# A four-layer graph network on one core: another order of the work in the cosine layer, and tile numbers read earlier in the last layer

### Which function is being tuned?

```python
def _L1_gnn_ref(x, adj, beta):
    norm2 = jnp.linalg.norm(x, axis=1, keepdims=True)
    cos = beta[0] * (x @ x.T) / (norm2 @ norm2.T + 1e-07)
    masked = cos + (1.0 - adj) * -1000000000.0
    P = jax.nn.softmax(masked, axis=1)
    return P @ x

def _L3_gnn_ref(x, adj, kernels, att_kernels):
    conv = jnp.einsum('nd,hdf->hnf', x, kernels)
    a_self = jnp.einsum('hnf,hf->hn', conv, att_kernels[:, :F])
    a_neigh = jnp.einsum('hnf,hf->hn', conv, att_kernels[:, F:])
    scores = jax.nn.elu(a_self[:, :, None] + a_neigh[:, None, :], alpha=1.0)
    mask = jnp.exp(adj * NEG_BIG) * NEG_BIG
    p = jax.nn.softmax(scores + mask[None, :, :], axis=-1)
    out = jnp.einsum('hnm,hmf->hnf', p, conv)
    return out.transpose(1, 0, 2).reshape(N, H * F)

h = jnp.maximum(_layernorm(x, axis=-1), 0.0)
x = x + _L0_gnn_ref(h, adj, ...)
h = jnp.maximum(_layernorm(x, axis=-1), 0.0)
x = x + _L1_gnn_ref(h, adj, L1_gnn_beta)
h = jnp.maximum(_layernorm(x, axis=-1), 0.0)
x = x + _L2_gnn_ref(h, adj, ...)
h = jnp.maximum(_layernorm(x, axis=-1), 0.0)
x = x + _L3_gnn_ref(h, adj, L3_gnn_kernels, L3_gnn_att_kernels)
```

### Which lines change?

In the cosine layer, pairs now lie beside steps 22 to 83. ScalarE does the dense exponential of a step ahead of a pair's two sums. A new short VectorE operation (`gauge1`) multiplies the pair's scale into its dot products, so that one exponential serves both rows of a pair; the rows are added to their sums (`gain1`) one step after their lift. The far tiles are divided by their sums in four operations of five tiles each, scattered without the residual, and the residual is added later: the rows of `x1` are loaded into a spare stretch (`x1_far`), and one addition over 20 tiles follows the reload of the whole result. In the last layer, the tile numbers of the next step's pairs are read after the mask operation of this step and ahead of `gain`, and 72 pairs are laid beside the dense steps in place of 80.

```diff
@@ -25,12 +25,14 @@
 BLOCKS = HEAD * P // NB
-TURNS = 80
+TURNS = 72
 FIRST_STEP = 12
...
 TURNS1 = 72
+FIRST1 = 22
+LAST1 = 84
 ROW1 = F + 3
@@ -199,10 +201,11 @@
         product = view(15028, 2 * (F + 1) * 4, F32).rearrange("p (k c) -> p k c", c=F + 1)
-        dot2 = view(16064, 16, F32).rearrange("p (r k) -> p r k", k=2)
-        scale2 = view(16080, 16, F32).rearrange("p (r k) -> p r k", k=2)
-        weight2 = view(16096, 16, F32).rearrange("p (r k) -> p r k", k=2)
-        per_row1 = view(16112, FAR * 4, F32)
+        dot2 = view(16064, 32, F32).rearrange("p (r k) -> p r k", k=2)
+        scale2 = view(16096, 32, F32).rearrange("p (r k) -> p r k", k=2)
+        weight2 = view(16128, 32, F32).rearrange("p (r k) -> p r k", k=2)
+        per_row1 = view(16160, FAR * 4, F32)
+        x1_far = view(53632, FAR * 512, F32).rearrange("p (i f) -> p i f", f=F)
         work = view(65792, 8192, F32).rearrange("p (b c) -> p b c", c=NB)
@@ -313,7 +316,7 @@
-            return [s for s in range(TURNS1) if FIRST_STEP + s * (TURN_STEPS - FIRST_STEP) // TURNS1 == g]
+            return [s for s in range(TURNS1) if FIRST1 + s * (LAST1 - FIRST1) // TURNS1 == g]
@@ -407,8 +410,9 @@
                 sp.wait_ge(sem("x1_stored"), j * 16 + 16)
-            for u in range(TAIL):
-                sp.wait_ge(sem(f"row_out{u}"), 16 * len(range(u, FAR, TAIL)))
+            sp.wait_ge(sem("per_row1"), FAR // 5)
+            sp.dma_start(x1_far, x1_dram.rearrange("(i q) f -> q i f", q=P)[:, HEAD:T, :]).then_inc(sem("xr_in"), 16)
+            sp.wait_ge(sem("far_put"), 16 * FAR)
...
@@ -670,17 +674,10 @@
                         fetch(landed1[:, k, :], table1, index_now[:, k:k + 1], "late1")
-            pool.wait_ge(sem("per_row1"), 1)
-            for i in range(FAR + 2):
-                if i < FAR:
-                    if i >= TAIL:
-                        pool.wait_ge(sem(f"row_out{i % TAIL}"), 16 * (i // TAIL))
-                    fetch(landed1[:, i % TAIL, 0:F], x1_dram, row_ids[:, i:i + 1], f"x_row{i % TAIL}")
-                if i >= 2:
-                    pool.wait_ge(sem("x_row_done"), i - 1)
-                    pool.indirect_dma_start(attended, bass.IndirectOffsetOnAxis(row_ids[:, i - 2:i - 1].bitcast(U32), 0),
-                                            landed1[:, (i - 2) % TAIL, 0:F], None
-                                            ).then_inc(sem(f"row_out{(i - 2) % TAIL}"), 16)
+            for i in range(FAR):
+                pool.wait_ge(sem("per_row1"), i // 5 + 1)
+                pool.indirect_dma_start(attended, bass.IndirectOffsetOnAxis(row_ids[:, i:i + 1].bitcast(U32), 0),
+                                        sum1[:, i, 1:F + 1], None).then_inc(sem("far_put"), 16)
@@ -732,17 +729,17 @@
                     if i >= TAIL:
-                        pool.wait_ge(sem(f"row_out{i % TAIL}"), 16 * (i // TAIL) + 16 * len(range(i % TAIL, FAR, TAIL)))
+                        pool.wait_ge(sem(f"row_out{i % TAIL}"), 16 * (i // TAIL))
                     pool.indirect_dma_start(landed[:, i % TAIL, 0:F], None, x2_dram,
...
                 if i >= 2:
-                    pool.wait_ge(sem("x_row_done"), FAR + i - 1)
+                    pool.wait_ge(sem("x_row_done"), i - 1)
                     pool.indirect_dma_start(out, bass.IndirectOffsetOnAxis(row_ids[:, i - 2:i - 1].bitcast(U32), 0),
...
             for u in range(TAIL):
-                pool.wait_ge(sem(f"row_out{u}"), 32 * len(range(u, FAR, TAIL)))
+                pool.wait_ge(sem(f"row_out{u}"), 16 * len(range(u, FAR, TAIL)))
@@ -836,11 +833,8 @@
             def weights2(s, r):
-                act.wait_ge(sem("lift1"), s * 2 + 2)
-                act.wait_ge(sem("dot2"), s * 2 + 2)
-                for k in range(2):
-                    nc.scalar.activation(weight2[:, r, k:k + 1], dot2[:, r, k:k + 1], ACT.Exp, bias=nbeta,
-                                         scale=scale2[:, r, k:k + 1]).then_inc(sem("weight2"), 1)
+                act.wait_ge(sem("gauge1"), s + 1)
+                nc.scalar.activation(weight2[:, r, :], scale2[:, r, :], ACT.Exp, bias=nbeta).then_inc(sem("weight2"), 1)
@@ -850,14 +844,18 @@
             for g in range(STEPS):
+                exponents(g, g % 4)
+                for s in beside1(g)[:1]:
+                    dots2(s, s % 4)
+                for s in beside1(g - 1)[1:]:
+                    weights2(s, s % 4)
                 if g + 2 < STEPS:
                     norms_of(g + 2)
-                for s in beside1(g):
-                    dots2(s, s % 2)
-                exponents(g, g % 4)
-                for s in beside1(g):
-                    weights2(s, s % 2)
-                if g == TURN_STEPS:
+                for s in beside1(g)[1:]:
+                    dots2(s, s % 4)
+                for s in beside1(g)[:1]:
+                    weights2(s, s % 4)
+                if g == LAST1:
                     turns = act.value_load(control[0:1, 1, 4:5], min_val=1, max_val=FAR * KEEP // 2)
@@ -1518,7 +1516,7 @@
-            def finish1(j, b):
+            def finish1(j, b, far=False):
@@ -1527,6 +1525,10 @@
                 for s in range(4):
+                    if far:
+                        ins = nc.vector.tensor_scalar(x_part[:, s, :], sums1(b, s)[:, 1:F + 1], rinv[:, s:s + 1], None,
+                                                      ALU.mult)
+                        continue
                     ins = nc.vector.scalar_tensor_tensor(x_part[:, s, :], sums1(b, s)[:, 1:F + 1], rinv[:, s:s + 1],
@@ -1548,8 +1550,14 @@
+            def gauge1(s, r):
+                dve.wait_ge(sem("dot2"), s * 2 + 2)
+                dve.wait_ge(sem("lift1"), s * 2 + 2)
+                nc.vector.tensor_tensor(scale2[:, r, :], scale2[:, r, :], dot2[:, r, :], ALU.mult
+                                        ).then_inc(sem("gauge1"), 1)
+
             def gain1(s, r, first, i):
-                dve.wait_ge(sem("weight2"), s * 2 + 2)
+                dve.wait_ge(sem("weight2"), s + 1)
                 to = sum1[:, bass.ds(i, 1), :].rearrange("p o c -> p (o c)")
@@ -1574,43 +1582,45 @@
                         lift(s, 0, 0, "late1", s - (TURNS1 - 1), i)
+                        gauge1(s, 0)
                         gain1(s, 0, 0, i)
...
                 c.wait(dve)
-                nc.vector.memset(zero_col, 0.0).then_inc(sem("per_row1"), 1)
-
-            def leave_row1(i):
-
-                u = i % TAIL
-                dve.wait_ge(sem(f"x_row{u}"), i // TAIL * 16 + 16)
-                nc.vector.scalar_tensor_tensor(landed1[:, u, 0:F], sum1[:, i, 1:F + 1], per_row1[:, i:i + 1],
-                                               landed1[:, u, 0:F], ALU.mult, ALU.add).then_inc(sem("x_row_done"), 1)
+                for i in range(0, FAR, 5):
+                    rows = sum1[:, i:i + 5, 1:F + 1]
+                    nc.vector.tensor_tensor(rows, rows, per_row1[:, i:i + 5].unsqueeze(2).to_broadcast([P, 5, F]), ALU.mult
+                                            ).then_inc(sem("per_row1"), 1)
...
             for g in range(STEPS):
-                if g == FIRST_STEP:
+                if g == FIRST1:
                     unit_own()
-                for s in beside1(g):
-                    if s not in tiles:
+                    for s in beside1(g):
                         tiles[s] = tile_of(s)
-                    lift(s, s % 2, 2 * s % LAND, f"landed{s % (LAND // 2)}", s // (LAND // 2) + 1, tiles[s])
+                for s in beside1(g)[:1]:
+                    lift(s, s % 4, 2 * s % LAND, f"landed{s % (LAND // 2)}", s // (LAND // 2) + 1, tiles[s])
+                for s in beside1(g - 1)[1:]:
+                    gauge1(s, s % 4)
                 if g + 1 < STEPS:
...
                 masked(g, g % 4, adj_u8[:, g % T:g % T + 1, g // T * NB:(g // T + 1) * NB])
-                for s in beside1(g + 1):
-                    tiles[s] = tile_of(s)
-                for s in beside1(g):
-                    gain1(s, s % 2, 2 * s % LAND, tiles[s])
+                if g >= FIRST1:
+                    for s in beside1(g + 1):
+                        tiles[s] = tile_of(s)
+                for s in beside1(g)[1:]:
+                    lift(s, s % 4, 2 * s % LAND, f"landed{s % (LAND // 2)}", s // (LAND // 2) + 1, tiles[s])
+                for s in beside1(g)[:1]:
+                    gauge1(s, s % 4)
+                for s in beside1(g - 1):
+                    gain1(s, s % 4, 2 * s % LAND, tiles.pop(s))
                 if g % T == 3 and g > T:
                     finish1(g // T - 1, (g // T - 1) % 2)
-                if g == TURN_STEPS:
+                if g == LAST1:
                     late_turns1()
-                if TURN_STEPS < g <= TURN_STEPS + FAR:
-                    leave_row1(g - TURN_STEPS - 1)
             finish1(BLOCKS - 1, (BLOCKS - 1) % 2)
@@ -1619,10 +1629,11 @@
                         masked(j * T + t, t % 4, adj_u8[:, t:t + 1, bass.ds(j * NB, NB)])
-                    finish1(j, 1)
-
-
```

(29 more changed lines are left out.)

### What does the profiler show before the change?

One profiled execution on the slowest core, in us unless ns is written; L12 is line 12 of the kernel. 1 busy time (PEld: TensorE's weight loads), 2 busy tenths in 40 slices (PEclk: granted clock), 3 DMA queues, 4 the chain that ended last, 5 costly groups with the idle time before them and its releaser, 6 DMA issues.

```text
span 2135.4 us, 32333 instructions
## 1 busy us (share of the span) xinstructions
PE 1348.2 (63%) x8485; PEld 868.0 (41%) x8485; DVE 1476.5 (69%) x3616; ACT 710.2 (33%) x1423; POOL 841.0 (39%) x945
## 2 busy tenths in 40 slices
PE   4899950166666664013656657548998757666777
PEld 3566630155555554013434435335556741111111
DVE  5899981499998998226576667483227337888898
ACT  4666500000000000002466776330002016666666
POOL 0000005266657666730555555400001026555545
PEclk9899975555555555555888898859998778888799
DMA  3999720221111111241322212300000231112211
GB/s 120 313 323 323 259 45 11 58 43 43 43 36 49 42 43 43 51 67 40 87 35 59 42 40 46 84 0 1 1 1 17 71 20 14 41 41 50 41 42 43
DMA packets 127899, 145.65 MB, mean 68 GB/s; under 512 B 25666, under 2 KB 110947, under 8 KB 127401
## 3 DMA queue, kind: packets, MB, share of 16 engines
q1 hardware_dynamic: 100816, 91.77, 14.3%
q0 software_dynamic: 26976, 52.58, 11.7%
HBM read 126.60 MB, written 17.66 MB: 68 GB/s over the span
## 4 chain that ended last, share of the span: by engine, by line
PE 25%; DVE 24%; issue 23%; DVEq 9%; POOL 7%; ACT 5%; DMA 5%; SPq 0%; POOLq 0%; ACTq 0%
PE ps L973 8%; PE ps L562 8%; DVE arena L1793 3%; DVEq L1423 3%; PE ps L1124 3%; PE ps L988 3%; DVE arena L1751 2%; DVE arena L1745 2%; ACT arena L835 2%; POOL arena L643 2%; ACT arena L829 2%; DVE arena L1557 2%; DVE ps L1415 2%; DVE arena L1544 1%; POOL sorted_lists L600 1%
## 5 line engine op out<-in xcount | busy, mean ns | idle before, releaser
L1028 PE MATMUL ps<-ident_bf,arena 128*128 128x128 bf16 x2272 | 268.0, 312 | 201.9 <-DVE small L1415 167.9
L622 POOL DMA_INDIRECT arena<-v_table,index_now x320 | 304.3, 951 | 157.8 <-DVE arena L1426 90.2
L1028 PEld LDWEIGHTS ps<-ident_bf,arena 128*128 128x128 bf16 x2272 | 230.8, 146 | 239.3 <-DVE small L1415 204.8
L1149 PE MATMUL ps<-arena 128*65 128x512 f32 x384 | 224.1, 714 | 48.8 <-DVE arena L1751 48.8
L705 POOL DMA_INDIRECT arena<-head_rows,arena x160 | 154.0, 963 | 195.1 <-DVE arena L1793 83.1
L973 PE MATMUL ps<-arena,adj 128*128 128x385 bf16 x1024 | 212.4, 331 | 9.8 <-DVEq L1206 9.8
L1070 PE MATMUL ps<-arena 128*128 128x129 f32 x768 | 125.2, 313 | 120.2 <-DVE arena L1519 120.2
L643 POOL DMA_INDIRECT arena<-unit_rows,arena x144 | 139.2, 967 | 149.3 <-DVE arena L1557 77.5
L1070 PEld LDWEIGHTS ps<-arena 128*128 128x128 f32 x768 | 109.0, 217 | 195.4 <-DVE arena L1519 177.3
L1247 DVE MAX8 arena<-ps 128x8 f32<-128x512 f32 x256 | 176.5, 690 | 10.3 <-PE ps L988 7.2
L1415 DVE CUSTOM_DVE_ANT_0 ps<-arena,ps,small 128x2048 f32<-128x2048 f32 x71 | 167.2, 2355 | 16.4 <-issue 14.2
(11 more groups left out here) (267 smaller groups left out, 2260.7 us busy)
## 6 DMA issues: line engine op xcount, KB each, us to landing
arena<-adj_t SPq DMA_DIRECT2D x128, 512.0 KB, 5.3
arena<-v_table,index_now POOLq DMA_INDIRECT x320, 2.5
x_rows<-arena SPq DMA_DIRECT2D x2, 2048.0 KB, 11.4
arena<-head_rows,arena POOLq DMA_INDIRECT x160, 2.6
arena<-unit_rows,arena POOLq DMA_INDIRECT x144, 2.6
head_rows<-arena SPq DMA_DIRECT2D x1, 2112.0 KB, 6.7
unit_rows<-arena SPq DMA_DIRECT2D x1, 2096.0 KB, 7.2
v_table<-arena POOLq DMA_DIRECT2D x32, 64.0 KB, 4.7
```

The lines of the kernel that those rows point to most:

```text
L622: pool.indirect_dma_start(gathered[:, s % SLOTS, :], None, table, bass.IndirectOffsetOnAxis(index_now[:, s:s + 1].bitcast(U32), 0)).then_i ...
L1028: ins = nc.tensor.matmul(ps[:, 4 * half + t // 4, (t % 4) * P:(t % 4 + 1) * P], column[:, tt:tt + 1].to_broadcast([P, P]), ident_bf[:], st ...
L1149: ins = nc.tensor.matmul(ps[0:FH + 1, 4 + b * 2 + h, :], cp[:, t, h, :], work3[w][:, h, :], start=(t == 0), stop=(t == T - 1))
```

### What were the times without the change?

| what | value |
|---|---|
| time, median of three runs | 2131.01 us |
| profiled execution, its own time | 2137.09 us |
| span of its trace | 2135.4 us |
| mean granted TensorE clock over the span | 0.752 of full speed |
| busy, share of the span | PE 63%, DVE 69%, ACT 33%, POOL 39% |
| first L1514 of the cosine layer starts | 1031.2 us |
| first and last L1544 (pairs beside the dense steps) start | 1071.7 and 1310.0 us |
| L1530, the last block of the cosine layer, starts | 1371.51 us |
| L1519 without pairs starts, four in a row | 1040.56, 1042.41, 1044.27, 1046.12 us |
| cosine layer's pair fetches, POOL L643 | x144, 967 ns each, DMA landing 2.6 us |
| first and last L1772 (tile loads of the last layer) | 1792.7 and 2057.0 us, x80 |
| L1745 without pairs starts, in a row | 1768.23, 1770.49, 1772.76 us |
| dense PE work of a last-layer step at full clock, L1149 x4 and L1136 x2 | 1.93 and 0.39 us |
| L1149 x3 at half clock | 2.77 us |
| dense PE work of a cosine step, L1070 x8 and L1064 x2, at full clock | 1.16 and 1.12 us |

### Faster or slower?

The kernel now needs 4.5% less time.

The changed kernel takes 2036.45 us (median of 4 runs, 2036.11 to 2041.08) against 2132.8 us for the kernel before on the same chip: a ratio of 0.9552, 95% interval 0.9532 to 0.9572. The medians are 96.35 us apart. The profiled execution has a span of 2034.7 us against 2135.4 us, 100.7 us less; the execution of the kernel before that was traced took 2137.09 us, 4.3 us above its median, which is most of the difference between the two figures.

The account below looks back on a forecast made before the run. The prediction took VectorE and its hand-offs to ScalarE to bound both stretches. From 2131 us it subtracted 65 (cosine layer with reload) and 38 (last layer), giving 2028, and allowed 3 for GpSimd: 2031 us, between 2008 and 2058.

Parts of the forecast that it names:

- Cosine layer, the step: Cosine layer's stretch with pairs: VectorE alone sets the step, 2.85 us with one pair, 4.5 with two; 62 steps, 193 us.
- GpSimd running short: Cosine layer's fetches: GpSimd needs about 2.5 us a pair, 180 us in all, just beneath VectorE; 3 us allowed.
- Cosine layer, around the pairs: Cosine loop outside the pairs: 11.2 us own-row wait hidden; 44 plus 4 us ahead, 3 plus 24 us behind.
- The reload: Behind the cosine layer: 1.3 MB more cost 5.5 us and the addition 3 us, 8.5 us given back.
- The last layer: Last layer's loop: earlier tile reads and eight fewer empty pairs make 60 steps take 228 us against 266, 38 less.
- The rival, a slow TensorE clock: Both loops: TensorE held at 1.2 GHz gives last-layer steps of 4.4 us, cosine steps 3.3, about 2160 us; slower: chance 0.02.

### Why the forecast time held, and which of its terms did not

**The main cause.** The change took idle time off VectorE, the engine that sets the step in both loops: of 100.7 us between the two traces, 82.2 us are idle time of VectorE (658.9 to 576.7 us) and 18.5 us are its busy time. The time fell in three places: by 33.5 us in the cosine layer's stretch with pairs, by 27.8 us in the steps ahead of and behind it, and by 43.5 us in the last layer. The reload of the cosine layer's result took 6.6 us back, and 2.5 us lie ahead of the change's reach. Of the parts that were put back or applied by themselves, ScalarE's order in the cosine layer had the largest effect. Before, the mask of every step with a pair waited 0.67 us for an exponential that stood behind the pair's two sums, 39.9 us over the stretch; afterwards no such wait is left in it. With the sums put back ahead of the exponential in the changed kernel, the stretch with pairs grew from 208.1 to 248.5 us and the kernel lost 40 us. With that order alone put into the kernel before, the stretch shrank from 241.6 to 220.5 us and the kernel won 20.5 us. The two sizes differ because the parts aren't additive: with the sums ahead, the stretch takes 4.0 us a step with or without the rest of the change.

**Cosine layer, the step.** The forecast was that VectorE alone would set it, at 2.85 us with one pair and 4.5 us with two, 193 us for the 62 steps, and that GpSimd, at 180 us for all fetches, would stay just beneath; 3 us were allowed for GpSimd running short. It took 208.1 us, and both halves of the forecast were off. With one row of each pair fetched instead of two, and VectorE's work the same, the stretch took 181.4 us and the kernel was 30 us faster. So VectorE's own pace was 12 us better than forecast: from mask to mask, steps with one lift (the first operation of a pair) took 2.83 us on average, as forecast, but those with two only 3.28 us. The fetches cost 26.7 us, where 3 us had been allowed. This is the step that failed: each fetch takes 0.94 us and 0.30 us of issue, two to a pair, and that was counted; left out was the round trip. A slot of the ring of four pairs is fetched into only when its pair has been added up, and the rows land 2.5 us after issue. GpSimd idled 47.6 us for slots and VectorE waited 24.6 us for landings:

```profile
POOL arena L647 <- DVE arena L1565: 47.6, 28, 18.2
DVE arena L1546 <- DMA arena<-unit_rows,arena: 24.6, 25, 1.9
```

The additions, placed a step later so that VectorE need not wait for the pair's exponential, hold each slot longer. Put back into their own step they made no difference in time: 28.4 us of waits on ScalarE came where 24.6 us of landing waits had been.

**Cosine layer, around the pairs.** Forecast was that a start at step 22 hides the 11.2 us wait for the tiles' own rows, and that 12 plain steps replace the steps that waited for residual rows. Both came as forecast: ahead of the pairs 44 and 4 us were forecast and 41.5 and 5.7 us measured, behind them 27 us forecast and 24.8 us measured, against 59.3 us before. With the pairs moved back to steps 12 to 73 the wait was 13.59 us and the kernel 17 us slower. What taking the residual out of the layer brings was not measured by itself; before, VectorE waited 19.9 us for residual rows behind the pairs, and now no such wait is there. The loop as a whole was forecast 74 us shorter and is 61.3 us shorter; the miss is the stretch with pairs.

**The reload.** Forecast: 8.5 us given back, 5.5 of it for 1.3 MB more and 3 for the addition over 20 tiles. Measured: 6.6 us, of which 2.83 us is the addition. The rest is VectorE's idle time, which grew from 13.96 to 17.71 us, and the bytes are not its main part: the reload landed 10.8 us after its issue against 10.2 us before. It was issued later. SyncE issued it 6.8 us after the store of the last block, and 3.7 us before the change:

```profile
1372.66 0.38 SPq L408 DMA_DIRECT2D attended_rows<-late  x1
...
1376.35 0.80 SPq L421 DMA_DIRECT2D arena<-attended_rows  x1
```

It had to wait for the last of the 20 scatters, which GpSimd issued at 1311.36 us, 2.6 us after that store (1308.79 us), and the loading of `x1` was issued in between. In the kernel with the pairs at steps 12 to 73, whose scatters were over in time, the reload was issued 4.9 us after the store, and VectorE idled 16.24 us. So the forecast was near here with another mechanism than the one at work.

**The last layer.** Forecast was 38 us less; measured 43.5 us. A step with one pair takes 3.33 us (3.5 forecast, 3.76 before), one with two 4.69 us (5.0 forecast, 5.77 before). The numbers of the tiles are loaded into registers of VectorE; now these loads run under the mask of 1.22 us. They took 0.30 us each with 0.19 us of register work behind, and the forecast had counted only the idle time that the profile showed, 0.27 us and 0.58 us. Summed: 40 x 0.43 + 20 x 1.08 = 39 us for the loads, 8 x 1.36 = 11 us for the empty pairs, less 7.5 us of new landing waits. With 80 pairs instead of 72 the kernel was 13 us slower, which agrees with the second term. No run put the loads back by themselves, so the first term is read from the traces alone.

**The rival, a slow TensorE clock.** It did not come. In the cosine layer's stretch with pairs the granted clock was 0.84 before and 0.92 after, and in the last layer's 0.81 before and 0.88 after; TensorE was busy a larger share of both (63% to 69% and 66% to 70%), and VectorE waited 0.3 us for it in the first of them. The price of the rival, 2160 us, was too low in one term: it took 3.3 us for a cosine step at half clock, and in the kernel before the eight and the two matmuls of such a step took 2.09 and 1.91 us there, 4.0 us together. The last layer's stretch with pairs before, and then after (stretch, its length, busy time and count of PE, PEld, DVE, ACT and POOL, granted clock, DMA share, GB/s):

```profile
1792.00:2060.00 268.00, 176.40 (x372) 40.48 (x372) 230.28 (x606) 164.74 (x282) 146.37 (x152) 0.81 0.20 41
```

```profile
1734.00:1957.00 223.00, 156.47 (x362) 37.42 (x362) 209.78 (x554) 156.49 (x262) 172.62 (x136) 0.88 0.21 44
```

**The sum.** Forecast was 65 us less for the cosine layer with its reload and 38 for the last, with 3 us allowed: 2031 us from 2131 us. The traces have 54.7 and 43.5 us less, and 2.5 us less ahead of the change's reach; the medians are 96.35 us apart, and the kernel takes 2036.45 us. That the forecast came within 5.5 us is in part luck: the fetches cost 24 us more than allowed while VectorE's own steps took 12 us less, and the last layer won 5.5 us more than forecast.

What stays open: how the 12 us beyond ScalarE's order in the stretch with pairs are shared between the single exponential and the spacing of the pairs, since the later additions made no difference when they were put back; and what the moved residual and the earlier register loads each bring by themselves. No run separated these.

### What carries over to other kernels?

When several small dependent operations ride beside a dense loop on two engines, look at which operation ends the wait of the engine that sets the step, and put the one that it waits for first in the other engine's queue; here that one reordering won 20.5 us alone and cost 40 us when it was undone, of 96 us in all. Once the step is shorter, count the next engine's work as a round trip (slot freed, issue, landing), not as a sum of its instructions. Work that holds a ring's slot one step longer may only exchange one wait for another, so price both.

### What was not expected of the hardware?

GpSimd's indirect DMA has no fixed length in the last layer. Its mean rose from 963 to 1252 ns with the denser steps:

```profile
L705 POOL DMA_INDIRECT arena<-head_rows,arena x160 | 154.0, 963 | 195.1 <-DVE arena L1793 83.1
```

```profile
L702 POOL DMA_INDIRECT arena<-head_rows,arena x144 | 180.3, 1252 | 130.5 <-DVE arena L1751 80.0
```

The timeline of GpSimd and VectorE, after, shows which one is long. The fetch at 1863.73 begins while VectorE runs L1756, which reads PSUM and one operand in SBUF, and takes 0.94 us. The one at 1864.98 begins while VectorE runs the mask, L1762, whose two operands are both in SBUF, and takes 1.77 us:

```profile
1863.51 1.21 DVE L1756 SCALAR_TENSOR_TENSOR arena<-arena,ps 128x1024 f32<-128x1024 f32 x1
1863.73 0.94 POOL L702 DMA_INDIRECT arena<-head_rows,arena  x1 [0.30 <-issue]
...
1864.72 1.22 DVE L1762 SCALAR_TENSOR_TENSOR arena<-arena,adj 128x1024 f32<-128x1024 f32 x1
1864.98 1.77 POOL L702 DMA_INDIRECT arena<-head_rows,arena  x1 [0.30 <-issue]
```

The other fetches that began under these two operations in that stretch agree. The 56 that began under L1756 took 0.94 or 0.95 us. The 56 that began under the mask took the longer the earlier they began: 2.00 us at 0.04 us into it, 1.77 us at 0.26, 1.43 us at 0.60 and 1.01 us at 1.01, as if each ended some 2.0 us after the mask's start. In the kernel before only 10 of 152 began under the mask. The effect does not show under short operations: 7 fetches that began under a sum of 0.25 us (L1802), with both operands in SBUF too, took 0.94 us.

The Trainium skill, page "SBUF — State Buffer", section "Who interferes with whom", says that a VectorE instruction with two SBUF inputs contends with a GpSimd instruction that reads SBUF, that the contention is an exclusive lock, and that the order of issue decides who is blocked. The fetches under the mask agree with that, as do the 0.94 us beside an operation that reads PSUM; those under the short sums do not show it, and no run here took the contention away.

Two fetches with their issue, 0.94 + 1.77 + 2 x 0.30 = 3.3 us, are as long as the step of 3.33 us. That does not show that GpSimd sets the last layer's pace, since the second fetch ends some 2.0 us after VectorE's mask begins, whenever that is; eight more pairs cost 13 us, where 8 x 3.3 = 26 us would be expected of a pace set by GpSimd.

A register load from SBUF on VectorE's queue took 0.30 us. The Trainium skill, page "DMA: Bandwidth & Descriptors", section "Latency and other measured facts", has a floor of about 600 ns for a `tensor_load`; this trace has 0.30 us, and 0.49 us with the register work behind it, and the measurement decides.
